# Vision tower on one core: the order and the queues of the first loads, and VectorE's order of work behind them

## The edit

The embedding weights and both image transfers are each split in two, one half on SyncE's queue and one on ScalarE's; the image transfers are split by partitions, the weights by chunks of the contraction. The order on SyncE's queue is now images 0, embedding weights, images 1, w_qkv; on ScalarE's it is images 0, embedding weights, bias row, images 1, w_proj, and then the small ones. The counts of the semaphores follow. On VectorE, tiles 0, 1 and 2 are taken ahead of parts of the weight extremes, and the class token's statistics come after them.

```diff
--- before.py
+++ after.py
@@ -355,20 +355,25 @@
                 else:
                     mark(ins)
 
+        def load_images(engine, t, half):
+            p = slice(64 * half, 64 * half + 64)
+            xr = x.rearrange("(t b) (h r) w c -> t (b h) (r w c)", t=2, r=PATCH)
+            engine.dma_start(area_a[p, t * PATCH * IMG * CH:(t + 1) * PATCH * IMG * CH], xr[t][p, :]).then_inc(x_in[t], 16)
+
+        def load_weights(engine, half):
+            c = slice(KC // 2 * half, KC // 2 * (half + 1))
+            engine.dma_start(tokw_sb[:, c, :], tok_w.rearrange("(c p) d -> p c d", p=128)[:, c, :]).then_inc(tokw_in, 16)
+
         @block.sync
         def _(sp):
-            xr = x.rearrange("(t b) (h r) w c -> t (b h) (r w c)", t=2, r=PATCH)
-            def load_images(t):
-                sp.dma_start(area_a[:, t * PATCH * IMG * CH:(t + 1) * PATCH * IMG * CH], xr[t]).then_inc(x_in[t], 16)
-
-            load_images(0)
+            load_images(sp, 0, 0)
+            load_weights(sp, 0)
+            load_images(sp, 1, 0)
             sp.dma_start(w_row[0:HALF, 0:6, :], w_qkv.rearrange("(c p) d -> p c d", p=HALF)).then_inc(w_in, 16)
-            sp.dma_start(w_row[0:HALF, 6:8, :], w_proj.rearrange("(c p) d -> p c d", p=HALF)).then_inc(w_in, 16)
-            load_images(1)
 
             for t in range(2):
-                sp.wait_ge(x_in[t], 16)
-            sp.wait_ge(tokw_in, 16)
+                sp.wait_ge(x_in[t], 32)
+            sp.wait_ge(tokw_in, 32)
             sp.wait_ge(w_in, 32)
             for a in range(2):
                 half = slice(a * FH, (a + 1) * FH)
@@ -521,7 +526,7 @@
             def embed(j):
                 pe.wait_ge(xt_ready, j + 1)
                 if j == 0:
-                    pe.wait_ge(tokw_in, 16)
+                    pe.wait_ge(tokw_in, 32)
                 if j >= 2:
                     pe.wait_ge(embed_done, j - 1)
                 for k in range(KC):
@@ -828,7 +833,7 @@
 
             def pack(j):
 
-                v.wait_ge(x_in[j // SIDE], 16)
+                v.wait_ge(x_in[j // SIDE], 32)
                 v.tensor_copy(x_c[:, j, :].rearrange("p (r s) -> p r s", s=SEG),
                               x_sb[:, j // SIDE, :, j % SIDE, :]).then_inc(packed_v, 1)
 
@@ -891,21 +896,21 @@
             mark(v.tensor_scalar(pay[0:B, NT - 1, COL_ROW:COL_ROW + 1], smalli[0:B, NT:NT + 1], float(-NO_ROW), None, ALU.add))
             pack(0)
             pack(2)
+            v.wait_ge(tokb_in, 16)
+            embedded(0)
+            embedded(1)
+            pack(4)
             v.wait_ge(w_in, 32)
             mark(v.tensor_reduce(w_max[h96], wr, AX.X, ALU.max))
+            embedded(2)
+            then(v.tensor_reduce(w_min[h96], wr, AX.X, ALU.min))
+            pack(6)
             v.wait_ge(small_in, 16 * 3)
             then(v.bn_stats(bn[:, NT - 1, :], pay[:, NT - 1, 0:C]))
             part_variance(0)
-            v.wait_ge(tokb_in, 16)
-            embedded(0)
-            then(v.tensor_reduce(w_min[h96], wr, AX.X, ALU.min))
-            pack(4)
-            embedded(1)
+            embedded(3)
             weight_scales()
-            embedded(2)
-            pack(6)
             part_rows(0)
-            embedded(3)
             v.wait_ge(vec, marked())
             part_variance(1)
             residue_of(0)
@@ -1333,8 +1338,11 @@
         def _(act):
             mark, _ = tally(act_s)
             h96 = slice(0, HALF)
-            act.dma_start(tokw_sb, tok_w.rearrange("(c p) d -> p c d", p=128)).then_inc(tokw_in, 16)
+            load_images(act, 0, 1)
+            load_weights(act, 1)
             act.dma_start(tokb_row[:, :], tok_b.partition_broadcast(128)).then_inc(tokb_in, 16)
+            load_images(act, 1, 1)
+            act.dma_start(w_row[0:HALF, 6:8, :], w_proj.rearrange("(c p) d -> p c d", p=HALF)).then_inc(w_in, 16)
             act.dma_start(bs_row[:, :], bs.partition_broadcast(128)).then_inc(small_in, 16)
             act.dma_start(ws_sb[:, :, :], ws.rearrange("(k p) e -> p k e", p=HALF)).then_inc(small_in, 16)
             act.dma_start(pay[0:B, NT - 1, 0:C], cls_tok.rearrange("a b c -> (a b c)").partition_broadcast(B)).then_inc(small_in, 16)
@@ -1344,7 +1352,7 @@
                           allow_slow_non_contiguous=True).then_inc(bq_in, 16)
 
             def pack(j):
-                act.wait_ge(x_in[j // SIDE], 16)
+                act.wait_ge(x_in[j // SIDE], 32)
                 act.copy(x_c[:, j, :].rearrange("p (r s) -> p r s", s=SEG),
                          x_sb[:, j // SIDE, :, j % SIDE, :]).then_inc(packed_a, 1)
 
```

## The program it belongs to

```python
h = einsum('bnd,de->bne', patches(x), L0_tok_W) + L0_tok_b      # 64 x 16 x 768 times 768 x 192
h = concatenate([broadcast(cls_tok), h], axis=1)                # 64 x 17 x 192
h = h + attn(layernorm(h), w_qkv, b_qkv, w_proj, b_proj)
h = h + ffn(layernorm(h), Ws, bs, W1, b1, W2, b2)               # 8 experts, one for each token

def fq_weight(w):                      # on w_qkv and w_proj, a scale for each row
    mn = minimum(w.min(axis=1, keepdims=True), 0.0)
    mx = maximum(w.max(axis=1, keepdims=True), 0.0)
    scale = maximum((mx - mn) / 255, EPS)
    zp = -128 - round(mn / scale)
    return (clip(round(w / scale) + zp, -128, 127) - zp) * scale

def attn(x, ...):
    y = fq_act(x @ fq_weight(w_qkv).T + b_qkv)   # fq_act: one scale from the extremes of all of y
    ...
```

## The kernel as it stood

| | before |
|---|---|
| median of three runs | 236.63 us |
| the profiled execution's own time | 235.91 us |
| its span | 234.1 us |
| mean granted TensorE clock over the span | 0.812 |
| busy: PE, DVE, ACT, POOL | 179.9, 174.6, 133.8, 37.1 us |
| images, from issue to landing (median of two) | 10.2 us |
| embedding weights, to landing | 10.1 us |
| w_qkv and w_proj, to landing | 9.3 and 10.0 us |
| class token, to landing | 13.1 us |
| VectorE, weight scales | first at 20.66, last ends at 21.92 us |
| TensorE, fifth embedding | begins at 23.87 us |
| TensorE, first product with the attention weights (L578) | begins at 35.67 us |

### One profiled run, no edit

One profiled execution on the slowest core, in us unless ns is written; L12 is line 12 of the kernel. 1 busy time (PEld: TensorE's weight loads), 2 busy tenths in 40 slices (PEclk: granted clock), 3 DMA queues, 4 the chain that ended last, 5 costly groups with the idle time before them and its releaser, 6 DMA issues.

```text
span 234.1 us, 4409 instructions
## 1 busy us (share of the span) xinstructions
PE 179.9 (77%) x1552; PEld 140.5 (60%) x1552; DVE 174.6 (75%) x451; ACT 133.8 (57%) x192; POOL 37.1 (16%) x61
## 2 busy tenths in 40 slices
PE   2889997996999653487982330798879999999970
PEld 2878984754999652477981230783545665656650
DVE  3449699999899889999577989864646776666641
ACT  0634751657799989997106530235576677677510
POOL 8500104000000000000000003176011111122111
PEclk9999999999655555587555555599999999999997
DMA  6979980000897000000007960022500000000000
GB/s 239 309 231 326 292 173 10 1 0 0 254 326 231 1 0 0 3 0 0 3 3 209 400 270 0 0 70 80 171 9 18 15 20 16 3 17 22 31 9 0
DMA packets 16789, 22.03 MB, mean 94 GB/s; under 512 B 1951, under 2 KB 15968, under 8 KB 16384
## 3 DMA queue, kind: packets, MB, share of 16 engines
q1 hardware_dynamic: 13616, 19.31, 26.5%
q0 software_dynamic: 992, 1.69, 2.2%
q10 hardware_dynamic: 2160, 0.75, 1.4%
HBM read 18.86 MB, written 3.24 MB: 94 GB/s over the span
## 4 chain that ended last, share of the span: by engine, by line
PE 49%; DVE 26%; ACT 12%; DMA 6%; issue 3%; ACTq 1%; POOL 1%; DVEq 0%; POOLq 0%
PE ps L790 10%; PE ps L768 7%; DMA pay<-in_cls_tok_dram 6%; PE ps L635 5%; PE ps L778 4%; ACT area_d L1461 4%; PE ps L763 4%; PE ps L736 3%; DVE small L936 3%; PE ps L670 3%; DVE small L935 3%; PE ps L621 2%; DVE small L930 2%; DVE small L931 2%; PE ps L497 2%
## 5 line engine op out<-in xcount | busy, mean ns | idle before, releaser
L1280 DVE TENSOR_TENSOR area_a<-ps,area_d 64x384 f32<-64x384 f32 x48 | 26.7, 555 | 10.7 <-PE ps L770 9.5
L790 PE MATMUL ps<-w_sb,area_a 128*64 x144 | 25.5, 327 | 2.0 <-issue 1.1
L792 PE MATMUL ps<-area_c,area_a 128*64 128x192 f32 x144 | 25.5, 327 | 0.0
L790 PEld LDWEIGHTS ps<-w_sb,area_a 128*64 128x64 f32 x144 | 19.6, 137 | 8.3 <-issue 6.1
L653 PE MATMUL ps<-identb,area_a 96*102 96x96 bf16 x128 | 11.1, 257 | 12.6 <-ACT area_d L1461 10.3
L481 POOL DMA_INDIRECT out_dram<-area_a x12 | 11.7, 972 | 56.1 <-DVE area_a L1295 56.1
L1552 ACT ACTIVATE area_a<-ps 128x768 f32<-128x768 f32 x12 | 9.7, 810 | 17.7 <-PE ps L778 17.7
L792 PEld LDWEIGHTS ps<-area_c,area_a 128*64 128x64 f32 x144 | 19.6, 137 | 0.0
L528 PE MATMUL ps<-area_d,area_a 128*128 128x192 f32 x96 | 17.2, 329 | 1.7 <-DVE pay L837 1.1
L653 PEld LDWEIGHTS ps<-identb,area_a 96*102 96x102 bf16 x128 | 9.7, 171 | 14.0 <-ACT area_d L1461 11.2
L770 PE MATMUL ps<-area_a 128*64 128x384 f32 x48 | 18.1, 499 | 0.0
(11 more groups left out here) (245 smaller groups left out, 440.6 us busy)
## 6 DMA issues: line engine op xcount, KB each, us to landing
w_sb<-in_L_ffn_W_dram SPq DMA_DIRECT2D x6, 768.0 KB, 9.5
area_a<-in_x_dram SPq DMA_DIRECT2D x2, 1536.0 KB, 10.2
w_sb<-in_L_ffn_W_dram SPq DMA_DIRECT2D x2, 1536.0 KB, 12.2
area_d<-in_L_ffn_b_dram SPq DMA_DIRECT2D x1, 3072.0 KB, 14.4
w_rest<-in_L_ffn_W_dram SPq DMA_DIRECT2D x2, 768.0 KB, 15.3
slots<-area_c SPq DMA_DIRECT2D x1, 1176.0 KB, 7.1
area_a<-slots SPq DMA_DIRECT2D x1, 784.0 KB, 4.9
area_c<-in_L_ffn_b_dram SPq DMA_DIRECT2D x1, 768.0 KB, 7.8
```

What stands on the lines that cost most here:

```text
L790: pe.matmul(ps[unit(0), Y_BANK, 0:C], h_t[k][:, f, unit(0)], w2_sb[:, even, f, :], start=f == 0, stop=f == FC - 1)
L792: mm = pe.matmul(ps[unit(1), Y_BANK, 0:C], h_t[k][:, f, unit(1)], w2_odd[k][:, f, :], start=f == 0, stop=f == FC - 1)
L1280: v.tensor_tensor(g_sb[k][unit(u), a * FH:(a + 1) * FH], ps[unit(u), 2 * k + a, 0:FH], b1_rows[unit(u), e[u], a * FH:(a + 1) * FH], ALU.ad ...
```

## Measured

The edit cost 4.8% of the run time.

The changed kernel took 248.16 us (median of four, 245.99 to 252.0) against 235.85 us before: the ratio is 1.0476 (95% interval 1.0347 to 1.0605), so it is slower by some 11 us. The profiled execution shown here is of a disturbed state (252.0 us; the other three took 245.99 to 249.03 us), and so is that of the run with the bias columns on SyncE's queue (247.27 us), so their later stages are not compared with those of before, and the ratios of all runs are of undisturbed executions alone.

What follows compares the result with a forecast made beforehand. The prediction took the first 36 us to decide, with TensorE fed by VectorE and ScalarE. A class row 2.9 us late holds up the fifth embedding, 2.6 reaching the end: 236.6 + 2.6 = 239.2 us, 236.0 to 241.5 in 8 of 10.

Steps and rivals of the forecast that it cites:

- I expect that at about 8.7 us: At the start, ScalarE's table load begins at about 8.7 us instead of 7.28, the first embedding at about 11.9 instead of 11.01.
- The term of 1.4 us: Start of ScalarE's queue: three more transfer issues, judged by its first seven of 0.45 to 2.25 us, move the table load from 7.28 to 8.7 us.
- The 2.25 us beside issues of 0.5 us before: ScalarE's first seven issues before the change, which the prediction gave as 0.45 to 2.25 us each.
- VectorE's order: Second embedding's end to class row: 9.0 us of VectorE work delays the fifth embedding from 23.87 to 26.8 us; 2.6 us reach the end.
- The way to a faster kernel that the prediction named: Cheap ScalarE issues, TensorE starting at 10.7 us, later slack absorbing the class row's delay: 235.3 us; faster by over 2% had chance 0.02.
- the removed waits: TensorE's 1.13 us at its third embedding and some 0.4 us before the next turn go, 1.5 us in all.

## Afterwards

### Why the prediction was wrong

The prediction was 239.2 us (236.0 to 241.5): a small loss, from VectorE's new order. The changed kernel took 248.16 us.

**The main cause is in the new loads, and it has two parts, of which the first makes the second worse.** The new loads alone, with VectorE's old order, took 242.81 us, 1.0301 times the kernel before; the whole change took 1.0476 times as long, and the rest came with VectorE's new order on top of the late loads. The image transfers, halved by partitions, ran at 227 GB/s from 2 to 9 us instead of 326, and ScalarE, which now had large transfers on its own queue, stood 10.34 us instead of 2.25 in the issue of a last small one. ScalarE packs images and takes the turned ones from PSUM, so no embedding could begin before it was free. The first embedding therefore began at 20.03 us instead of 11.01. With the halves made by columns it began at 15.45 us (kernel 242.23 us); with the small bias loads on SyncE's queue instead, at 15.31 us (243.04 us); with both, at 10.12 us, and the kernel took 236.95 us, 1.0043 times the kernel before (1.0001 to 1.0085).

**Step that failed: "I expect that at about 8.7 us", of ScalarE's table load, which stands right behind its issues.** The prediction priced three more issues at 1.4 us together, from the 0.45 to 2.25 us of those before, and put the first embedding at about 11.9 us. But an issue's duration was not a property of the transfer issued: the same 0.8 KB transfer took 2.25 us before, 4.28 us with the partition halves alone on SyncE's queue, 5.96 us with column halves and 10.34 us in the changed kernel, and on SyncE's queue it held SyncE for 7.08 us. These durations fit an engine that is held until its queue has drained far enough: on ScalarE's queue they grew with the bytes queued ahead and with the slowness at which they moved. Bytes alone do not explain it: the small loads issued just ahead of it, behind the same large ones, took 0.45 to 0.61 us, and in every run it came right behind a column of 576 separate values. Which limit of the queue it meets was not measured. The 2.25 us beside issues of 0.5 us before were the sign of this, and the prediction passed over it. The term of 1.4 us was 9.2 us: the table load began at 16.51 us instead of 7.28, and the first embedding at 20.03 us.

**Step that was missing: the rate of a transfer to 64 partitions.** The prediction took the bytes to arrive as before or earlier. With nothing altered but the halving by partitions, both halves on SyncE's queue, the rate from 2 to 9 us was 222 GB/s instead of 326 and the first image copy began at 13.46 us instead of 7.61; with halves by columns on two queues it was 350 GB/s. The Trainium skill, page "SBUF — State Buffer", section "Door 1: The DMA port swizzle", has a transfer to partitions 0 to 63 reach 8 ports of 16, at 196 GB/s for 1 MiB, and the section "Can I just issue two DMAs to hit both halves?" says that two such transfers at once serialize. The trace agrees: 177 to 202 GB/s in the 2 us windows from 4 to 12 us of the run with the halves alone. The page "DMA: Bandwidth & Descriptors" of the Trainium skill, section "Rules for kernel authors", advises against two transfers to disjoint partition halves. The trace agrees here too: 222 GB/s with both halves on one queue and 227 on two, against 326 for transfers to all 128 partitions.

**VectorE's order: the direction was right, the sizes were not.** The prediction said that the class row would come late, hold up the fifth embedding by 2.9 us and pass 2.6 us on. With the new order alone the fifth embedding began only 1.2 us later, at 25.08 us instead of the 26.8 forecast. Of the difference 1.1 us is the start, since the second embedding ended at 15.93 us and not at 17.0 (0.9 of that was the forecast delay by ScalarE's issues, which this run does not have), and 0.6 us is VectorE's work from there to the class row, 8.4 us instead of 9.0. The product with the attention weights then began 2.9 us later, which meets the forecast number by luck: TensorE, having waited 2.92 us, took 3.88 us for the fifth embedding instead of 2.20, with the granted clock at 0.50 (1.2 GHz) from 26 to 28 us, and the prediction had no such term. The wait alone does not decide this: with the halves made by columns the fifth embedding took 2.20 us after the same wait. The whole kernel took 1.0009 times (0.9947 to 1.0071) what it took before, so a loss of 2.6 us is outside the interval. In its profile the stage from the logarithms to the projection was 3.2 us shorter (30.6 against 33.8 us), with the clock granted at 1.00 and 0.75 from 110 to 120 us where it had been 0.50. Why the clock came back there is not shown by these runs. It is not a saving of the new order: with the old order the same stage took 31.4 us with the new loads alone and 30.7 us with the partition halves alone, and with the new order and both repairs of the loads it took 32.9 us.

**The two parts of the change cost more together than apart.** On good loads the new order cost nothing that can be measured (1.0009 times); on the slow loads it took the ratio from 1.0301 to 1.0476, some 4.1 us, though with an interval that leaves the size rough (1.0347 to 1.0605). From the first embedding to the attention product 24.4 us passed with the new loads and the old order, 30.9 us in the profile with both. In that profile TensorE's wait of 2.92 us for the class row accounts for about half of the difference; most of the rest is half speed behind it: the fifth embedding 4.19 us instead of 2.20, the next transposes 1.45 instead of 0.82. With the column halves, where no half speed followed, 27.7 us passed, 3.4 us more than with the old order. On the old loads TensorE lost 1.5 us in waits for VectorE (1.13 and 0.36 us), which the new order removed in return. On the late loads with the old order TensorE was busy for all 16 us from 24 to 40 us, so there was nothing there to remove.

**The way to a faster kernel that the prediction named** was that ScalarE's issues cost little and the removed waits count, for 235.3 us; 236.6 less the 1.5 us removed is 235.1. Its first half came about only with both repairs, the halves by columns and the small bias loads on SyncE's queue: the first embedding began at 10.12 us, 0.9 us earlier than before. The lead ended at the class row, in a wait of 3.80 us, and the kernel was not faster (1.0043). With w_proj behind the images, VectorE's first reduction waited for it until 16.98 us, which took 0.79 us of that lead. The repaired loads with VectorE's old order were not run, so what the repaired loads are worth by themselves is open.

### What to carry to other kernels

If a large load is to be split, split it by columns rather than into halves of the partitions: the same bytes on the same queues moved at 350 instead of 227 GB/s here. Large transfers with a load of many small pieces behind them belong on the queue of an engine that has nothing else to do; where ScalarE must issue them, look at the length of its last issues, since one of 0.8 KB held it for up to 10.34 us. Before a reordering is priced by the wait that it removes, count what now stands between the last event and the one short result that another engine waits for.

### What the runs showed of the hardware that was not expected

- The issue of one 0.8 KB transfer took from 2.25 to 10.34 us, by what was queued ahead of it and how fast that moved.
- The shares of busy time of the DMA engines were as high at 227 GB/s (1.04) as at 326 GB/s (0.92). A full DMA row does not mean a full rate.
- In each profile with the new order TensorE waited 2.92 to 3.80 us at the class row, and the embedding behind that wait took 3.88, 3.82, 4.19 and 4.19 us in four of five profiles, and 2.20 us in the fifth, after the same wait of 2.92 us.
- With the new loads alone the granted clock row stands at 1.00 from 18 to 22 us, while the twelve matmuls of the first embedding took 3.95 us, as at the lower level; with the bias columns on SyncE's queue it stands at 1.00 from 14 to 20 us, and they took 4.18 us. The duration of the matmuls told more than the clock row.
- One later stage, from the logarithms to the projection, took between 30.6 and 33.8 us in six profiles, 30.7 to 33.8 us with VectorE's old order and 30.6 to 32.9 us with the new one. A difference of 3 us between two spans can come from this stage alone.
